# Memory stage of a fused transformer block: comparisons of the lone head cut into halves of eight places, other slots for the picks and the row maxima

**Profile.** The page is one execution under the profiler, slowest core; times in us unless marked ns, Lnnn a source line. Parts: engine busy times, 40 slices in busy tenths (PEclk is TensorE's granted clock), DMA queues, the critical chain, the costliest instruction groups (busy, mean ns, idle before and its releaser), DMA issues.

```text
span 7335.1 us, 119453 instructions
## 1 busy us (share of the span) xinstructions
PE 6210.0 (85%) x26443; PEld 3698.4 (50%) x26443; DVE 5262.1 (72%) x19353; ACT 4308.1 (59%) x9562; POOL 2807.5 (38%) x4080
## 2 busy tenths in 40 slices
PE   5225597094999999999999999999999999999996
PEld 4215354062555555555555555555555555555554
DVE  3362254474888888888888788888887888878884
ACT  2121243053676667676777667666766676767774
POOL 2124301643343434343434444443434343434343
PEclk8556799596999999999999999999999999999997
DMA  4527343344222222222222222222222222222222
GB/s 145 143 58 265 88 133 101 67 102 117 54 63 60 70 54 63 60 59 64 60 63 59 70 60 63 59 70 53 69 53 72 53 69 54 59 64 66 57 59 75
DMA packets 460476, 563.59 MB, mean 77 GB/s; under 512 B 186323, under 2 KB 416632, under 8 KB 457459
## 3 DMA queue, kind: packets, MB, share of 16 engines
q1 hardware_dynamic: 397011, 455.12, 23.1%
q0 software_dynamic: 62752, 100.66, 5.4%
HBM read 348.01 MB, written 80.41 MB: 58 GB/s over the span
## 4 chain that ended last, share of the span: by engine, by line
PE 54%; DVE 11%; issue 7%; ACT 4%; DMA 1%; DVEq 0%; SPq 0%; ACTq 0%; POOL 0%
PE mem_ps_kv L2162 35%; PE mem_ps_z L2151 9%; DVE mem_wt L2471 5%; PE mem_ps_c L2237 3%; ACT mem_ex L2303 2%; PE mem_ps_c L2222 1%; PE mem_ps_c L2229 1%; DVE mem_mx L2527 1%; PE mem_ps_s L2212 1%; DVE mem_ps_s L2522 1%; PE mem_ps_s L2229 1%; PE mem_ps_s L2222 1%; DVE mem_ps_c L2522 1%; PE mem_ps_a L2182 1%; DVE mem_match L2615 1%
## 5 line engine op out<-in xcount | busy, mean ns | idle before, releaser
L2162 PE MATMUL mem_ps_kv<-mem_wt,mem_table 128*128 128x488 f32 x8064 | 4061.2, 585 | 212.6 <-DVE mem_wt L2471 198.2
L2303 ACT ACTIVATE mem_ex<-mem_ps_z,mem_lift 128x488 f32<-128x488 f32 x4032 | 2669.4, 665 | 919.7 <-PE mem_ps_z L2151 840.6
L2471 DVE SCALAR_TENSOR_TENSOR mem_wt<-mem_ps_z,mem_ex 128x488 f32<-128x488 f32 x4032 | 2652.0, 659 | 640.3 <-ACT mem_ex L2303 580.1
L2151 PE MATMUL mem_ps_z<-mem_Zc,mem_pick 128*128 128x488 f32 x4034 | 2731.1, 677 | 35.5 <-DVE mem_kvT L2675 17.6
L2162 PEld LDWEIGHTS mem_ps_kv<-mem_wt,mem_table 128*128 128x128 f32 x8064 | 1449.2, 190 | 1227.7 <-DVE mem_wt L2471 838.7
L2731 POOL DMA_INDIRECT mem_fetch<-lone_rows,mem_ids x1362 | 1342.5, 986 | 491.7 <-issue 418.5
L2151 PEld LDWEIGHTS mem_ps_z<-mem_Zc,mem_pick 128*128 128x128 f32 x4034 | 768.5, 191 | 672.9 <-issue 672.9
L2692 POOL TENSOR_TENSOR mem_cand<-mem_lists 122x64 f32<-122x64 f32 x635 | 131.9, 240 | 1714.9 <-DVEq L2414 1714.9
L2349 ACT ACTIVATE mem_fetch<-mem_fetch,mem_share 104x128 f32<-104x128 f32 x1376 | 543.1, 396 | 0.0
L2707 POOL TENSOR_TENSOR mem_S<-mem_S,mem_cut 122x256 f32<-122x256 f32 x127 | 78.0, 614 | 792.9 <-DVEq L2446 792.9
L2237 PEld LDWEIGHTS mem_ps_c<-mem_vv,mem_PT 91*91 91x91 f32 x3132 | 301.4, 164 | 125.7 <-issue 125.7
(11 more groups left out here) (369 smaller groups left out, 8476.3 us busy)
## 6 DMA issues: line engine op xcount, KB each, us to landing
mem_xc<-x3T_halves SPq DMA_DIRECT2D x522, 136.5 KB
mem_Zc<-mem_Zh SPq DMA_DIRECT2D x508, 122.0 KB
mem_Zc<-mem_Zl SPq DMA_DIRECT2D x508, 122.0 KB
mem_xb<-x3T_halves SPq DMA_DIRECT2D x252, 122.0 KB
moe_w<-w SPq DMA_DIRECT2D x42, 704.0 KB
mem_fetch<-lone_rows,mem_ids POOLq DMA_INDIRECT x1362
tok_patches<-in_patches SPq DMA_DIRECT2D x32, 588.0 KB, 6.1
route_raw<-in_tableT SPq DMA_DIRECT2D x8, 2048.0 KB
```

The costliest lines, as they stand in the source:

```text
L2151: mm(ps_z[(b * NT4 + n) % RING][:, 0:BLK], pick[:, n % NT8], Zc[:, b % 2, n // NT8], start=True, stop=True).then_inc(z_done, 1)
L2162: last = mm(ps_kv[b % 2][:, 0:BLK], table[:, n], wt[:, (b * NT4 + n) % RING], start=n == 0, stop=n == NT4 - 1)
L2303: run(ex[:, k], ps_z[k][:, 0:BLK], ACT.Exp, bias=lift[:, 0:1]).then_inc(ex_ready, 1)
L2471: stt(wt[:, k], ps_z[k][:, 0:BLK], 0.0, ex[:, k], ALU.is_ge, ALU.mult).then_inc(wt_ready, 1)
```

**Starting point.**

| what | value |
|---|---|
| device time, median of 3 | 7332.34 us (7330.69 to 7332.38) |
| device time of the profiled execution | 7336.71 us |
| its span | 7335.1 us |
| busy over the span: TensorE, VectorE, ScalarE, GpSimd | 85%, 72%, 59%, 38% |
| TensorE's clock over the span, share of full speed | 0.923 |
| the chain of waits: product L2162, sums L2151, masking L2471 | 35%, 9%, 5% |

**Computes.**

```python
scores, idx = jax.lax.top_k(sim, PK_TOPK)                 # 16 of 64, for both halves
idx0, idx1 = idx[0], idx[1] * NUM_KEYS
index = (idx0[..., :, None] + idx1[..., None, :]).reshape(b, n, HEADS, 256)
score = (scores[0][..., :, None] + scores[1][..., None, :]).reshape(b, n, HEADS, 256)
final_scores, pk_idx = jax.lax.top_k(score, FINAL_TOPK)   # 16 places among the sums
final_indices = jnp.take_along_axis(index, pk_idx, axis=-1)
final_scores = jax.nn.softmax(final_scores, axis=-1)
...
k = jnp.einsum('bnhk,bnhkd->bnhd', kv_scores, keys_table[ind])
v = jnp.einsum('bnhk,bnhkd->bnhd', kv_scores, values_table[ind])
# then causal attention with q, k, v and the output projection
```

**Modification.** The comparison of a chunk is done as two instructions of eight places each (104 x 400 elements in place of 104 x 800) in six slots in place of three. GpSimd's multiplications of the chunks are put later and wait for both halves of their chunk. The maxima of the first two chunks move from slots (2, 24) and (3, 7) to (3, 9) and (3, 11); the third stays at (3, 14). The count of VectorE's steps in a unit grows by three.

```diff
--- before.py
+++ after.py
@@ -775,7 +775,7 @@
 C_ROWS, C_OUT = 6, 3
 U_LOAD, U_SCORES, U_COPY = (0, 0), (0, 4), (0, 6)
 U_SUMS, U_EXP = (1, 18), (2, 9)
-U_PICK = ((2, 21), (2, 23), (3, 8))
+U_PICK = ((2, 23), (2, 27), (3, 2))
 U_FETCH, U_SCALE, U_TREE, U_STORE = (3, 18), (4, 8), (5, 8), (5, 15)
 U_LISTS = [(0, n) for n in (7, 14, 15, 16, 17, 18, 20, 21, 22, 23, 24)] + [(1, n) for n in (6, 7, 14, 15)]
 U_INDEX = (1, 16)
@@ -783,10 +783,10 @@
 U_LOWER = (2, 7)
 U_PLACE = ((2, 14), (2, 14), (2, 15), (2, 15), (2, 16), (2, 16))
 U_FLOAT, U_SUM, U_INVERT, U_SHARE = (2, 17), (2, 17), (2, 18), (2, 18)
-U_MATCH = ((2, 18), (2, 20), (2, 21))
-U_ROW = ((2, 24), (3, 7), (3, 14))
+U_MATCH = ((2, 20), (2, 22), (2, 24), (2, 25), (2, 29), (2, 31))
+U_ROW = ((3, 9), (3, 11), (3, 14))
 U_IDS = (3, 15)
-NS = 6 * 5 + 2 + 9 + 1 + 6 + 4 + 3 + 3 + 1
+NS = 6 * 5 + 2 + 9 + 1 + 6 + 4 + 6 + 3 + 1
 
 
 def stage_route(nc, d):
@@ -2610,15 +2610,17 @@
                     step(dve_l, tt(share[:, q % 2], terms_l[:], sum_l[:].unsqueeze(2).broadcast_to((UC, UCH, TOPK)),
                                    ALU.mult))
                 done += 1
+                for k in range(2 * UCH):
+                    if (r, n) == U_MATCH[k]:
+                        c, some = k // 2, slice(k % 2 * 8, k % 2 * 8 + 8)
+                        step(dve_l, tt(match[:, c, some], number[:].unsqueeze(1).broadcast_to((UC, 8, NCAND)),
+                                       placed[:, c, some].unsqueeze(2).broadcast_to((UC, 8, NCAND)), ALU.is_equal))
                 for c in range(UCH):
-                    if (r, n) == U_MATCH[c]:
-                        step(dve_l, tt(match[:, c], number[:].unsqueeze(1).broadcast_to((UC, TOPK, NCAND)),
-                                       placed[:, c].unsqueeze(2).broadcast_to((UC, TOPK, NCAND)), ALU.is_equal))
                     if (r, n) == U_ROW[c]:
                         v.wait_ge(picked, at_unit(h, q, UCH, c + 1))
                         v.sem_inc(held, 1)
                         step(dve_l, nc.vector.tensor_reduce(row[:, c], match[:, c], AX.X, ALU.max))
-                done += 2 * UCH
+                done += 3 * UCH
                 if (r, n) == U_IDS:
                     sync(done)
                     step(dve_l, nc.vector.tensor_copy(ids[:, q % 2], row[:]))
@@ -2715,7 +2717,7 @@
                 for c in range(UCH):
                     if (r, n) == U_PICK[c]:
 
-                        g.wait_ge(dve_l, at_unit(h, q, NS, NS + (53, 54, 55)[c]))
+                        g.wait_ge(dve_l, at_unit(h, q, NS, NS + (54, 56, 58)[c]))
                         tt(match[:, c], match[:, c], rows_l[:, c].unsqueeze(1).broadcast_to((UC, TOPK, NCAND)), ALU.mult)\
                             .then_inc(picked, 1)
                 slot = (r - U_FETCH[0]) * NT4 + n - U_FETCH[1]
```

**Estimate beforehand.** TensorE was taken to set the pace, idle only for late masked weights. Removing 3.0 us and returning 1.3 us per unit nets 1.7 us, 28 times: 48 us, so 7285 us, 7258 to 7320 us in 8 of 10 cases.

**Effect.** The kernel now needs 0.57% less time.

| | before | changed |
|---|---|---|
| device time, median of 5 runs | 7332.34 us | 7287.79 us (7287.37 to 7299.15) |
| ratio to the kernel before, 95% interval | | 0.9943 (0.9928 to 0.9957) |
| span of the profiled execution | 7335.1 us | 7286.0 us |

What follows compares the result with a forecast made beforehand.

Steps and rivals of the forecast that it cites:

- TensorE sets the pace: Memory stage: TensorE idles only where masked weights come late, 197.6 us in 249 waits; VectorE changes pay only by shortening these.
- three waits of a unit: Idle TensorE at (2, 18) 0.96 us, (2, 21) 0.96 us and (3, 7) 1.10 us: 3.0 us per unit, 84 us in all.
- the stretched comparison: Comparison at (2, 21), 2.00 us in place of 0.99 while GpSimd multiplies the chunk before; gaps between halves should end this.
- a half takes about 0.5 us: Each half comparison: about 0.5 us, nearly fitting what a slot leaves; VectorE gains perhaps 0.1 us fixed cost per chunk.
- 1.3 us per unit come back: New waits from halves at (2, 29), (2, 31) and maxima at (3, 9), (3, 11): about 1.3 us per unit.
- The sum: Net gain over all units: 1.7 us per unit, 28 times, 48 us, so about 7285 us.

**Why the kernel became faster, and where the prediction missed.**

A unit is one of the 28 portions of the gathered head's work, each with three comparisons, three GpSimd multiplications and three row maxima. A slot is written (block since the unit began, slot in the block), and its length is the time from one product of TensorE to the next. The negation of the attention's maxima is a VectorE step on three numbers per partition, ahead of a masking product that TensorE needs.

The main cause: VectorE's third comparison of a unit ran beside a multiplication of GpSimd and had to wait until this ended, so that it took 2.00 us in place of 0.98 us and TensorE stood idle behind it. The change parts the two. With nothing changed but one wait of GpSimd, so that this multiplication comes after the comparisons, the kernel took 7302.5 us against 7334.2 us of the kernel before in the same comparison, 31.7 us less; the whole change brought 44.5 us. The second cause is that the first comparison left a slot that was full (2.23 to 1.37 us, 0.86 us in each of 28 units, 24 us). The third is slot (3, 7), from 2.72 to 1.22 us, 42 us in all units and the largest fall of one slot. 0.56 us of it came with the third multiplication leaving the slot (with the halves, but the row maxima in their old slots, the slot took 2.16 us), the other 0.94 us with a row maximum leaving it. Of the 0.56 us, 0.45 us is from the two units of each head in which this multiplication had met the negation (3.12 and 2.76 us became 2.04 us); the rest is one further unit of each head, whose negation took 0.42 us in both kernels (2.66 to 2.29 us), and is not explained. Moving the maxima gave little by itself, as most of their cost came back in their new slots: with nothing else changed the kernel took 7328.0 us, not told from no change. In all, 2.14 us per unit came back elsewhere, so the parts sum to more than the whole.

This is the behaviour that the Trainium skill describes on its page "SBUF — State Buffer", section "Who interferes with whom": an instruction of VectorE with two inputs in SBUF, or a tensor_scalar in a two-port mode, contends with GpSimd for a shared pair of ports, and whichever issues first keeps it for its whole instruction while the other stands. The traces agree: the comparison that began beside a GpSimd multiplication took 2.00 us in place of 0.98 us, and the stretched negations end 0.02 to 0.03 us after GpSimd's multiplication in all 28 units of the changed kernel. The same section says that a tensor_reduce does not contend; the row maxima agree, with 0.97 to 0.99 us, alone or beside GpSimd. That the negation runs in such a mode is taken from the page and was not tried here.

The prediction, point by point:

- That TensorE sets the pace and that only its waits for the masked weights count: right. In the stage the trace of the kernel before shows TensorE waiting for nothing else, but for six waits of 13.3 us in all at the turns from one head to the next. These waits fell by 66.4 us (197.6 to 131.2) for 44.5 us of time, while VectorE's busy time fell by 36 us, which by itself says nothing about the time.
- That three waits of a unit go away, worth 3.0 us: right in kind, too small. 3.49 us went. The missed 0.5 us lie in the main in slot (3, 7), put at 1.10 us from one unit, where 1.50 us went. In 14 of 28 units the negation there was stretched to 0.88 or 1.02 us by a multiplication, and the unit that was read is of the cheapest kind: TensorE stood about 1.93, 1.46, 1.55 and 1.10 us in the four units of each head. One unit's timeline was taken for all.
- That the stretched comparison is due to GpSimd and would vanish: right. With only the second multiplication held back until the third comparison was done, the whole comparison took 0.98 us in its old slot.
- That a half takes about 0.5 us and "nearly fits" a slot, so that halving helps: the half took 0.564 us, so two cost 1.13 us against 0.98 us, 0.15 us more where 0.1 us was forecast. That halving was needed was wrong. With whole comparisons in three spread slots and the same row maxima the kernel took 7267.6 us, 20 us less than with halves. About half of the 20 us is the first multiplication, which then ends before the negation: with halves, and this multiplication held back until after it, the kernel took 7278.2 us (by the intervals of their ratios these two kernels are not told apart). What helped in the emptied slots was the place, not the size; only among the list replacements did halves return less than a whole comparison (0.06 against 0.56 us per unit).
- That 1.3 us per unit come back, from the halves among the list replacements and from the two row maxima: 2.14 us came back. The two that were named returned 0.80 us together: the row maxima in their new slots 0.74 us (slots (3, 8) to (3, 12)), the halves among the replacements 0.06 us (slots (2, 30) and (3, 1)). What was not foreseen is the 1.35 us in slots (2, 23) to (2, 26): 0.65 us of it because the first multiplication now ran beside the negation (0.83 in place of 0.17 us; with this multiplication held back, the slots lost 0.65 us per unit), and 0.70 us from halves beside the attention's maxima and the first lists (these slots lose this as well when the comparisons are whole and at (2, 20) and (2, 24)).
- The sum, 1.7 us per unit and 48 us in all, was forecast at 7285 us, and 7288 us were measured. That they are so close is luck. Two misses nearly cancel: 0.5 us per unit too little removed, 0.8 us too little returned. The slots of the units give 36.8 us in place of 48 us, and the turns from one head to the next, for which the forecast had no term, differ by 11.8 us.

What stays open: 11.8 us of the difference between the two profiled spans lie in the four slots around each of the six turns from one head to the next, 61.2 us before and 49.4 us after. The change puts no work there. Part of it is time in which TensorE had nothing to wait for that the profile shows ("issue"), once at each turn, before and after:

```profile
PE mem_ps_z L2151 <- issue: 13.3, 6, 2.7
```

```profile
PE mem_ps_z L2151 <- issue: 9.0, 6, 1.9
```

In the traces of the other five kernels the sum of the four slots was 51.8, 55.8, 57.0, 57.5 and 64.5 us, in no order with the change made to them. So it moves by as much as this difference without anything being changed there. Whether by chance or with the program as a whole, one trace of each kernel does not tell; some of the 44.5 us may be no effect of the change.

**What to carry to other kernels.**

Before cutting an instruction into pieces, look at what ran on the other engine during it: a duration that is sometimes twice the minimum (here 983 to 2011 ns for one shape) can be a collision, and moving the release of the other engine by one count tests that and may bring most of the gain (31.7 of 44.5 us here). Then place the work where the pacing engine has slack, and check the neighbours of the moved release, since the small instruction that now meets it can hold the chain as long as the big one did. Measure a wait over all repetitions of a pattern, not in one.

**What was not expected of the hardware.**

- A TENSOR_SCALAR on 91 x 3 numbers took 0.17 us alone and 0.82 us (mean of the 28 units of the changed kernel at this place) beside a GpSimd multiplication of 104 x 800: the price was what was left of the other instruction, not the size of its own. It can be more than one: at 7246.64 us of the kernel before one such negation took 2.57 us, through two GpSimd additions in a row (7246.69 to 7249.18 us). The masking product, with one of its inputs in PSUM, was not touched: it took at most 0.67 us, alone and in the 112 cases of the changed kernel in which it ran wholly beside a TENSOR_TENSOR of GpSimd.
- Halving an instruction of 104 x 800 elements gave two of 0.564 us where the whole took 0.981 us, so about 0.15 us of each did not scale with the elements.
